# A gated cross-attention block on one core: V by chunks at the start, x transposed in one place, weight sums moved to VectorE

### What is the reference?

```python
x = x + tanh(g_xattn) * xattn(layernorm(x), ctx, mask, bias, ln_weight, w_q, w_k, w_v, w_out)
x = x + tanh(g_ffn) * ffn(layernorm(x), W_base, b_base, W_router, A, B)

def xattn(h, kv, m, bias, ln_weight, w_q, w_k, w_v, w_out):
    y = rmsnorm(h) * ln_weight
    q, k, v = y @ w_q.T, kv @ w_k.T, kv @ w_v.T         # 32 heads of 128
    p = where(m, softmax(where(m, q @ k.T + bias, -inf)), 0)
    return h + (p @ v) @ w_out.T

def ffn(h, ...):                                         # 8 experts of rank 16, the best two
    probs = softmax(h @ W_router.T); best two, normalised -> combine
    return h @ W_base.T + b_base + SCALING * sum_e combine_e * (h @ A_e.T) @ B_e.T
```

### What does the change do?

- The first V product comes in two chunks of 128 features: SyncE loads 256 KB pieces of context and weights, ScalarE and VectorE split them one by one, and TensorE runs all four token blocks on chunk 0 and then on chunk 1. `WARM_UP` is 30, not 50.
- All 16 weight sums of V and the first sum of context tokens are made on VectorE; the other token sums stay on GpSimd.
- Half 1 of x has a buffer of its own for the scaled tokens (`xs1`). Both halves are transposed around the end of group 1: half 0 behind the first token block of product 13, half 1 behind the last. The moments and `scale_tokens` come one or more products earlier, and the splits of x stand in group 2 and the first slot of group 3.
- In group 3, the loads of the first Q/K weights and biases stand behind the stores of M2, not of M7. VectorE makes the low parts of the first two Q/K weight units before the Q/K weight sums.
- `routing(3)` stands before `finish(2)`, and the last `hw_transposes` between the two halves of `base(7)`.

```diff
-WARM_UP = 50
+WARM_UP = 30
-X_SPLITS = ((0, 1), (2,), (3,), (4, 5), (6,), (), ())
+X_SPLITS = {(2, 1): (0,), (2, 2): (1,), (2, 3): (2,), (2, 4): (3,), (2, 5): (4,), (2, 6): (5,), (3, 0): (6,)}
@@ SyncE
-            load_ctx(0, 0)
-            load_wv(0, 0, 0)
+            for c, b_in, a_in in ((0, b11_in, a11_in), (1, ctx_in[0, 0], wv_in[0][0])):
+                sp.dma_start(ctx_raw[:, 0, c, :], ctx_t[0, :, c, :]).then_inc(b_in, 16)
+                sp.dma_start(first_wv(c), w_v[0:2, :, 2 * P * c:2 * P * c + 2 * P].rearrange("k p n -> p k n")).then_inc(a_in, 16)
             load_ctx(1, 0)
...
                     load_wv(g + 1, 1, 0)
-                store_v(g, M7)
-                if more:
-                    sp.wait_ge(sv_ok, 4 * g + 4)
-                    sp.wait_ge(wv_lo_ok, NP * g + 2)
-                    load_wv(g + 1, 0, 1)
                 else:
                     sp.wait_ge(xb_lo_ok, NP)
                     load_wq(0)
                     load_wq(1)
                     load_bias(0)
                     load_bias(1)
+                store_v(g, M7)
+                if more:
+                    sp.wait_ge(sv_ok, 4 * g + 4)
+                    sp.wait_ge(wv_lo_ok, NP * g + 2)
+                    load_wv(g + 1, 0, 1)
                 store_v(g, M3)
@@ GpSimd: wv_sum and its calls go, and the first token_sum of the context
-            token_sum(1, ctx_q, ct_ok, cb_lo_ok)
-            wv_sum(0, 1)
             pool.wait_ge(ctx_in[1, 1], 16)
             token_sum(2, ctx_q, ct_ok, cb_lo_ok)
-            wv_sum(0, 2)
             token_sum(3, ctx_q, ct_ok, cb_lo_ok)
@@ ScalarE
             def transposed_tokens(h):
                 act.wait_ge(xr_used, HALF * h + HALF)
+                if h == 0:
+                    act.wait_ge(ct_ok, 4)
...
-            token_hi(0, ctx_q, cb, ct_ok, cb_hi_ok, ctx_in)
-            wv_hi(0)
+            for c, b_in, a_in, hi_b, hi_a in ((0, b11_in, a11_in, early_hi_ok, early_hi_ok),
+                                              (1, ctx_in[0, 0], wv_in[0][0], cb_hi_ok, wv_hi_ok)):
+                act.wait_ge(b_in, 16)
+                act.activation(cb[M1][:, 0, c, :], ctx_raw[:, 0, c, :], ACT.Copy).then_inc(hi_b, 1)
+                act.wait_ge(a_in, 16)
+                act.activation(first_split(0, c), first_wv(c), ACT.Copy).then_inc(hi_a, 1)
...
-                if i == 0 and g in (2, 3):
-                    transposed_tokens(g - 2)
...
-                v_copies(v)
+                if (g, i) == (1, NP - 1):
+                    v_copies(v, (0,))
+                    transposed_tokens(0)
+                    v_copies(v, (1, 2, 3))
+                else:
+                    if (g, i) == (2, 0):
+                        transposed_tokens(1)
+                    v_copies(v)
...
-                if (g, i) == (1, 3):
+                if (g, i) == (1, 2):
                     act.wait_ge(cb_lo_ok, NP)
                     scale_tokens(0)
-                if (g, i) == (2, 3):
+                if (g, i) == (1, 4):
                     scale_tokens(1)
@@ VectorE
+            def first_sums():
+
+                ve.wait_ge(ctx_in[0, 1], 16)
+                ve.tensor_tensor(tt[0], ctx_q(0, 1), ctx_q(0, 0), ALU.subtract).then_inc(ct_ok, 1)
+                wv_sum(0, 1)
+                wv_sum(0, 2)
+
+            def wv_sum(g, n):
+
+                if n == 1:
+                    ve.wait_ge(wv_in[1][0], 16 * g + 16)
+                    ve.wait_ge(wv_in[1][1], 16 * g + 16)
+                    if g:
+                        ve.wait_ge(wv_lo_ok, NP * (g - 1) + VORD.index(M7) + 1)
+                    ve.tensor_tensor(sv[:, 0, :, :], raw_v_q(1, 0), raw_v_q(1, 1), ALU.add).then_inc(sv_ok, 1)
...
                 if v + 1 < NP * GROUPS:
                     wv_lo(v + 1)
+                if v == 0:
+                    first_sums()
+                if g and i < 2:
+                    wv_sum(g, i + 1)
                 v_sums(v)
+                if i in (1, 2):
+                    wv_sum(g, i + 2)
...
-                if (g, i) == (1, 3):
+                if (g, i) == (1, 1):
                     ve.wait_ge(x_in[1], 16)
                     moments(range(HALF, B), x_of, bn_ok, mv_ok)
...
+            wq_lo(0)
+            wq_lo(1)
             for n in range(1, 4):
                 wq_sum(0, n)
-            for u in range(WRING):
-                wq_lo(u)
+            wq_lo(2)
+            wq_lo(3)
...
+            routing(3)
             finish(2)
-            routing(3)
             hwt_lo(3)
@@ TensorE
+            def first_product():
+                for c, b_ok, a_ok, n in ((0, early_lo_ok, early_lo_ok, 2), (1, cb_lo_ok, wv_lo_ok, 1)):
+                    pe.wait_ge(b_ok, n)
+                    pe.wait_ge(a_ok, n)
+                    for t in range(HALF):
+                        mm = three_passes(pe, ps_va[t][:, :], [((cb[M1][:, 0, c, cols(t)], cb[M1][:, 1, c, cols(t)]),
+                                                                (wv[:, 0, 0, c, :], wv[:, 0, 1, c, :]))],
+                                          first=c == 0, last=c == 1)
...
-            for g in range(GROUPS):
-                for i in range(NP):
-                    v_product(NP * g + i)
-                if g in (1, 2):
-                    token_transposes(g - 1)
+            first_product()
+            for v in range(1, NP * GROUPS):
+                if v == 2 * NP - 1:
+                    v_product(v, (0,))
+                    token_transposes(0)
+                    v_product(v, (1, 2, 3))
+                    token_transposes(1)
+                else:
+                    v_product(v)
...
-            base(7)
+            base(7, (0, 1))
             hw_transposes(3)
+            base(7, (2, 3))
             up(3)
```

More of the change, by code:

```diff
@@ L93, in flamingo_block @@
         with first:
-            sb("x_pad0", [P, 11 * 2048], on=first)
+            sb("x_pad0", [P, 9 * 2048], on=first)
+            xs1 = sb("xs1", [P, HALF, D], on=first)
+            sb("x_pad2", [P, 2048], on=first)
             x_raw = [sb("x_raw0", [P, HALF, D], on=first)]
@@ L510, in _ @@
             pool.tensor_scalar(gated[:, 0, :], gated[:, 0, :], -1.0, 1.0, ALU.mult, ALU.add).then_inc(gs_ok, 1)
-            for n in range(1, 5):
-                wv_sum(2, n)
-            wv_sum(3, 1)
-            wv_sum(3, 2)
             pool.wait_ge(xf_ok, 2 * DC)
@@ L583, in wv_hi, with v_copies @@
                 act.activation(by_pair(wv[:, v % 2, 0, :, :]), by_chunk(wv_source(m)), ACT.Copy).then_inc(wv_hi_ok, 1)
-            def v_copies(v):
+            def v_copies(v, tokens=range(HALF)):
                 g, i = divmod(v, NP)
                 m = VORD[i]
-                for t in range(HALF):
+                for t in tokens:
                     if m in (M1, M5, M6, M4):
@@ L651, in _ @@
                     act.activation(tg[:, :], gate[:, :], ACT.Tanh).then_inc(tanh_ok, 1)
[L652 removed]
+                if (g, i) == (1, 2):
                     act.wait_ge(cb_lo_ok, NP)
                     scale_tokens(0)
[L655 removed]
+                if (g, i) == (1, 4):
                     scale_tokens(1)
[L657 to L659 removed]
+                for n in X_SPLITS.get((g, i), ()):
+                    token_hi(n, x_q, xb, xt_ok, xb_hi_ok)
             def product_done(n):
@@ L850, in _ @@
                     ve.tensor_reduce(allowed[:, :], mask8[:, :, :], AX.X, ALU.max).then_inc(allowed_ok, 1)
-                if g == 3:
-                    for n in X_SPLITS[i]:
-                        token_lo(n, x_q, xb, xb_hi_ok, xb_lo_ok)
+                for n in X_SPLITS.get((g, i), ()):
+                    token_lo(n, x_q, xb, xb_hi_ok, xb_lo_ok)
             ve.wait_ge(allowed_ok, 1)
@@ L1091, in _, with v_product @@
                 pe.transpose(ps_vd[3][:, 0:P], ident[:, :], ident[:, :])
-            def v_product(v):
+            def first_product():
[6 more added lines that the diff above has]
+                                          first=c == 0, last=c == 1)
+                        if c == 1:
+                            mm.then_inc(v_prod, 1)
+            def v_product(v, tokens=range(HALF)):
                 g, i = divmod(v, NP)
@@ L1280, in lora, with base @@
                 mm.then_inc(lora_ps, 1)
-            def base(t):
+            def base(t, chunks=range(DC)):
                 pe.wait_ge(x1t_lo_ok, t + 1)
-                three_passes(pe, ps_x1[t][:, :], [(tok1, (base_hi[:, c, :], base_lo[:, c, :])) for c, tok1 in enumerate(tokens1(t))],
-                             last=False)
+                three_passes(pe, ps_x1[t][:, :], [(tokens1(t)[c], (base_hi[:, c, :], base_lo[:, c, :])) for c in chunks],
+                             first=0 in chunks, last=False)
             def hw_transposes(g):
```

78 lines of the change are left out of this document (34 added, 44 removed).

### What did one profiled run look like?

The page is one execution under the profiler, slowest core; times in us unless marked ns, Lnnn a source line. Parts: engine busy times, 40 slices in busy tenths (PEclk is TensorE's granted clock), DMA queues, the critical chain, the costliest instruction groups (busy, mean ns, idle before and its releaser), DMA issues.

```text
span 855.9 us, 12491 instructions
## 1 busy us (share of the span) xinstructions
PE 839.2 (98%) x4402; PEld 713.0 (83%) x4402; DVE 534.7 (62%) x907; ACT 454.4 (53%) x1095; POOL 163.7 (19%) x135
## 2 busy tenths in 40 slices
PE   8899998989999999999999999999999999999998
PEld 7688886868888888888888888888888888888886
DVE  4775445657776777677767777777763454444445
ACT  5445556545666666666666666666764643330001
POOL 5544316401111111111111111112110000002210
PEclk9999999999999999999999999999999999999999
DMA  8364644282333432344244424443555766530001
GB/s 301 111 194 130 197 125 134 86 275 77 100 110 124 129 121 90 123 130 129 81 124 130 130 81 123 140 122 92 154 178 181 286 203 197 183 130 1 6 20 74
DMA packets 75933, 113.95 MB, mean 133 GB/s; under 512 B 5728, under 2 KB 40672, under 8 KB 75360
## 3 DMA queue, kind: packets, MB, share of 16 engines
q1 hardware_dynamic: 75872, 113.16, 41.5%
HBM read 77.48 MB, written 35.65 MB: 132 GB/s over the span
## 4 chain that ended last, share of the span: by engine, by line
PE 91%; DVE 3%; DMA 2%; ACT 2%; issue 2%; SPq 1%; POOL 0%; DVEq 0%; ACTq 0%; POOLq 0%
PE bank L273 73%; PE bank L1196 6%; PE bank L1179 6%; PE bank L1187 3%; DMA v_spill<-stage 1%; DVE wv L795 1%; PE bank L1091 1%; DMA raw_wo<-in_w_o 1%; ACT xs L612 1%; DVE cb L795 0%; DVE xb L795 0%; PE bank L1267 0%; PE bank L1126 0%; SPq L326 0%; ACT xb L571 0%
## 5 line engine op out<-in xcount | busy, mean ns | idle before, releaser
L273 PE MATMUL bank<-xb,wq 128*128 128x512 f32 x672 | 178.5, 401 | 2.4 <-DVE wq L795 2.2
L273 PE MATMUL bank<-cb,wq 128*128 128x512 f32 x672 | 177.9, 400 | 0.0
L273 PE MATMUL bank<-wo_hl,at_hl 128*128 128x512 f32 x768 | 177.9, 391 | 0.0
L273 PEld LDWEIGHTS bank<-wo_hl,at_hl 128*128 128x128 f32 x768 | 143.2, 188 | 29.3
L273 PE MATMUL bank<-wv,cb 128*128 128x512 f32 x672 | 157.7, 396 | 7.8 <-DVE stage L825 6.6
L273 PEld LDWEIGHTS bank<-wv,cb 128*128 128x128 f32 x672 | 127.7, 191 | 36.7 <-DVE wv L795 9.9
L535 POOL TENSOR_TENSOR bm<-bias_sb,mneg 128x512 f32<-128x512 f32 x64 | 74.6, 1166 | 404.0 <-DVE pr L909 385.5
L273 PEld LDWEIGHTS bank<-xb,wq 128*128 128x128 f32 x672 | 122.0, 189 | 26.2 <-DVE wq L795 2.6
L273 PEld LDWEIGHTS bank<-cb,wq 128*128 128x128 f32 x672 | 122.4, 189 | 23.3
L688 ACT ACTIVATE pr<-pr,nmax 128x128 f32<-128x128 f32 x256 | 99.2, 394 | 7.9 <-DVE nmax L911 7.9
L795 DVE TENSOR_TENSOR at_hl<-raw_at,at_hl 128x1024 fp32r<-128x1024 f32 x32 | 39.2, 1225 | 73.9 <-ACT wo_hl L704 73.7
(11 more groups left out here) (138 smaller groups left out, 980.3 us busy)
## 6 DMA issues: line engine op xcount, KB each, us to landing
v_spill<-stage SPq DMA_DIRECT2D x64, 256.0 KB, 3.5
raw<-in_w_qk SPq DMA_DIRECT2D x32, 512.0 KB, 5.4
v_sb<-v_spill SPq DMA_DIRECT2D x64, 256.0 KB, 3.2
at_spill<-at_sb SPq DMA_DIRECT2D x64, 256.0 KB, 2.8
raw_at<-at_spill SPq DMA_DIRECT2D x32, 512.0 KB, 3.9
raw_v<-in_w_v SPq DMA_DIRECT2D x16, 512.0 KB, 5.3
raw_wo<-in_w_o SPq DMA_DIRECT2D x32, 256.0 KB, 4.8
tok<-in_ctx_t SPq DMA_DIRECT2D x4, 512.0 KB, 7.1
```

What stands on the lines that cost most here:

```text
L273: mm = pe.matmul(dst, a, b, start=first and n == 0, stop=last and n == total - 1, skip_group_check=True)
```

### What were the times without the change?

| | |
|---|---|
| time, median of 3 runs | 858.48 us (857.56 to 858.68) |
| the profiled execution's own time | 857.71 us |
| its span | 855.9 us |
| mean granted clock of TensorE | 0.994 |
| TensorE busy | 839.2 us, 98% |
| VectorE busy | 534.7 us, 62% |
| ScalarE busy | 454.4 us, 53% |
| GpSimd busy | 163.7 us, 19% |

### What was predicted before the run?

TensorE was taken to bound the kernel (91% of the chain), so only its waits and half clock pay. Gains of 3.5 + 9.6 + 0.9 = 14.0 us from 858.5 gave 844.5, range 840.5 to 849.0.

### Faster or slower?

Run time went down by 1.5%.

The changed kernel takes 845.7 us (median; 845.2 to 846.8 in 4 runs) against 858.3 (857.6 to 858.7) for the one before, measured together: a ratio of 0.985, interval 0.984 to 0.987. That is 12.6 us less, 1.2 us more time than the 844.5 forecast. The profiled execution took 845.15 us with a span of 843.3.

The account below looks back on a forecast made before the run.

Parts of the forecast that it names:

- What bounds the kernel: Whole kernel: later work hangs on TensorE's queue alone, so what the V part saves arrives at the end whole.
- P4 to Q/K, 9.6 gained: From the fifth V product to the first Q/K product: 9.6 us saved by fewer waits and less half clock.
- the two 0.5 I had put at P10 and P23: At the eleventh and twenty-fourth V products: VectorE's queue, with moved weight sums, makes each 0.5 us late.
- The lock of the port: VectorE and GpSimd exclude each other for whole instructions reading two SBUF tensors; without it the sum would be 2.3 us lower.
- Rival (b): GpSimd takes the port between the third V product's two splits, which starts 2.4 us later: 846.9 us, chance 0.12.
- The start, 3.5 gained at P4: First group of V: the fifth product starts at 33.45 against 36.96, 3.5 us gained.
- the 21.05 forecast for P2: Third V product: starts at 21.05 us, after VectorE's sums and splits, behind a TensorE hole of 3.0 us.
- some tenths, which P2's wait swallows: Loads by halves at the start: they lose some tenths of a us, hidden in the third V product's wait.
- The half clock behind P2's hole: Third V product: runs at half clock after the hole, taking 6.94 us instead of 5.46.
- Rival (c): Third V product's hole is smaller, or the clock holds over it: 840.0 to 843.0 us, chance 0.13.
- The tail, 0.9: Before the last up product: copy and split lie under six matmuls, so TensorE's wait goes, 0.9 us gained.
- rival (a): Whole kernel: the gains come as summed, 844.5 us, own range 843 to 846.3, chance 0.60.

Follow-up runs that it names:

- late_x: The changed kernel with the splits of x in group 3 and the first Q/K loads behind M7's stores, as before: 853.9 us.
- pool_sums: The changed kernel with all 16 weight sums of V back on GpSimd: 850.1 us.
- ctx_halves: The changed kernel with only the first context quarter loaded by halves, the weights whole: 844.4 us in one run.
- w_halves: The changed kernel with only the first weight quarter loaded by halves, the context whole: 844.2 us in one run.
- hold_clock: The changed kernel with 34 filler transposes on TensorE before the third V product, its output changed: 844.1 us.
- unchunked: The changed kernel with the whole start undone (whole loads and splits, ordinary first product, 50 warm-up transposes): 842.8 us.
- sum2_late: The changed kernel with the second weight sum of group 0 moved behind the sums of the second V product: 843.1 us.
- tail_before: The changed kernel with finish(2) ahead of routing(3) and the last transposes ahead of all of base(7), as before: 846.8 us.
- whole_loads: The changed kernel with the first context and weight quarters loaded whole, splits and first product still in chunks: 844.2 us.
- warm50: The changed kernel with 50 warm-up transposes, not 30, halved loads kept: 843.9 us.

### Why was the prediction right, and where it was off?

**What bounds the kernel**: right. TensorE's queue carried every gain of the V part to the end whole: from 170.63 on the two kernels differ by 0.2 us in 668. The parts as measured, 2.06 up to P4, 9.36 from there to Q/K, 0.93 at the tail and this 0.20, add up to 12.55; the two profiled executions differ by 12.56. In late_x a loss of 8.6 us at the seventh Q/K product (187.39 against 178.79) is 8.3 in the time of the profiled execution.

**P4 to Q/K, 9.6 gained**: right. P4 started at 34.90, 2.06 before its old time, and Q/K began 182.05 - 170.63 = 11.42 earlier, so 9.4 came in between. (34.90 is worked out below pool_sums.) The terms hold one by one: no wait at P12 and P19, 0.62 and 0.59 for the two 0.5 I had put at P10 and P23, transposes of 16, 18 matmuls and 16 that cost only themselves, and no slow Q/K product. late_x undoes 8.1 of it. I had this down to the splits of x, though, and not to the sums as well. pool_sums shows that, with the splits where they are now, the sums on GpSimd would still cost about 4.4 by the medians, so the two moves share the gain.

**The lock of the port**: right, and more important than I made it. The Trainium skill, "SBUF — State Buffer", section "SBUF: two separate sides", says that it is exclusive and held for the whole instruction; the traces agree in the pairs shown (3.45 for 1.22 us, 3.16 to 3.41 for 1.23). Rival (b), GpSimd between P2's two splits, did not come: they ran at 19.45 and 20.58 back to back, and GpSimd followed at 20.80.

**The start, 3.5 gained at P4**: this is the step that failed, mis-sized at 3.5 where 2.1 came. It stood on "at the late end the first half is split by about 7.8 and P0 and P1 shift by 0.8, P2 not at all. So both ends give the same sum". My bounds were for the landing of the pieces themselves, and only the first halves kept them (split at 3.95 and 5.16). The second halves were split at 6.09 and 7.33, later than the whole quarters had been (5.07 and 6.55). A step on a half took 0.63 and 0.69 us, too, not half of 1.06 and 1.23. P0 had that in hand. What I didn't bound at all was the loads behind them. I carried over the 9.7 us of the last context quarter, its issue near 4.9 and the 1.36 between quarters from the kernel before, as if four pieces passed the queues like two whole ones, and put "two more DMA issues at the start" at nothing. In the trace after, SyncE issues that last quarter at 6.00 instead of 4.90, and it lands 10.0 us later instead of 9.7. In this execution the pieces and what follows them also pass more slowly, 281 and 336 GB/s where it had been 375 and 371, and the third load was 1.4 us late. P2's wait can't swallow that, since P2 waits for just these loads. That is the 1.5 us between the 21.05 forecast for P2 and 22.54, and with it nearly all of the 1.45 between 843.7 forecast for the profiled execution and 845.15. The advice in the Trainium skill, "DMA: Bandwidth & Descriptors", section "Measured (HBM→SBUF, 128 partitions, SWDGE, issued from GpSimd)", to batch 1 MiB or more pointed the right way; I had let it off with "some tenths, which P2's wait swallows". Its figures are for loads issued from GpSimd, and these are issued by SyncE. Here four pieces of 256 KB went more slowly, while loads of 512 KB, under its figure too, reached 375 and 371 GB/s; and with only two such pieces, in ctx_halves or w_halves, the third load was 0.1 or 0.3 us late.

**The half clock behind P2's hole**: right, in place and size (1.44 in the trace, 1.5 by hold_clock), though the size varies from one execution to the next. Rival (c), that the clock holds over a smaller hole, is what the profiled executions of unchunked and sum2_late show.

**The tail, 0.9**: right, by the 0.93 that tail_before brings back and by 0.36 us in hand after the change.

**The chances**: rival (a) came, inside its own range of 843 to 846.3. That the change could be improved by taking a part out I had not considered, though my own sum said so: with P2 unmoved by when P0 starts, the chunks could bring nothing.

### What carries over to other kernels?

When a stage waits for the last of a row of loads, splitting the first ones only brings the first start forward, and may delay the last: bound the issue and the landing of every load behind an edit, and ask what the next stall hangs on. Work moved off a "free" GpSimd also frees VectorE, where both read SBUF tensors, so price it by what its lock does to the other engine. A hole costs its length and what the clock does behind it; a microsecond less of hole can be worth 2.5 here, with the 1.5 of hold_clock.

### What did the runs show of the hardware that I had not expected?

- Two 512 KB loads at the head of the queue were cut into halves: each one cut alone (one execution each) delays the third load by 0.1 or 0.3 us, both together by 0.4 to 2.2 (8.39 to 10.12 against 7.95), differently from one of eight executions to the next. Each DMA more puts the issue of all behind it back by 0.45 to 0.50 us.
- The granted clock stayed at its upper level over holes of 0.84, 0.96, 1.88 and 2.36 us before P2, and was at half behind holes of 2.45, 2.53, 3.05, 3.32, 3.44, 3.73, 3.74 and 3.77 there. The half clock cost 1.3 to 1.7 us each time, and 2.8 once (behind 3.74). Length alone doesn't decide: before, it was also at half behind 2.18 us at the Q/K entry, and by the mean granted clocks whole_loads and warm50 went both ways from run to run.
- In the changed kernel a GpSimd sum and one on VectorE started 0.03 us apart (16.04 and 16.07): the second took 3.45 us for 1.22.
